# A gathered angle table, reordered steps around the cross attention, and a wait for the constants ahead of the second unit of a decoder layer

## The diff under test

The angles come from one gather by GpSimd, row by position, in place of the one-hot product: VectorE works out a row number in group 2, GpSimd gathers and scales. TensorE waits for the constants ahead of the second unit (`k` 0) in place of behind it. The context's hi and lo parts are made a few steps earlier in group 7. The second value projection is cut in halves, with the transposes of the normalised residual between them, and ScalarE's copy of the second rotated queries comes between the first and second exponential of the first cross group.

```diff
-ANGLES_GROUP, MASK_GROUP, CONTEXT_GROUP = 5, 6, 7
+POSITIONS_GROUP, MASK_GROUP, CONTEXT_GROUP = 2, 6, 7
-JOBS.insert(JOBS.index(("q", ANGLES_GROUP + 1)), ("angles", 0))
...
                 if (kind, g) == ("q", 1):
                     sp.dma_start(nw[:, :], norm_w).then_inc(norm_w_in, 16)
-                if (kind, g) == ("q", ANGLES_GROUP):
-                    sp.dma_start(pos_i[:, :], pos.partition_broadcast(P)).then_inc(pos_in, 16)
-                    sp.dma_start(table[:, :, :], rope_table).then_inc(table_in, 16)
+                    sp.dma_start(pos_i[:, :], pos.unsqueeze(1)).then_inc(pos_in, 16)
...
             nc.gpsimd.iota(diff_i[:, :], [[1, SEQ]], base=0, channel_multiplier=-1).then_inc(iota_done, 1)
+            pool.wait_ge(rows_done, 1)
+            nc.gpsimd.indirect_dma_start(angles[:, :], None, rope_table.rearrange("p c a -> (p c) a"),
+                                         bass.IndirectOffsetOnAxis(ap=row_i[:, 0:1], axis=0)).then_inc(angles_in, 16)
+            pool.wait_ge(angles_in, 16)
+            for c_dst, s_dst, scale in ((cos, sin, SM_SCALE), (cos_q, sin_q, 1.0)):
+                nc.gpsimd.tensor_scalar(c_dst[:, :], angles[:, 0:64], scale, None, ALU.mult).then_inc(angles_done, 1)
+                for half, sign in enumerate((-scale, scale)):
+                    nc.gpsimd.tensor_scalar(s_dst[:, half, :], angles[:, 64:128], sign, None, ALU.mult)\
+                        .then_inc(angles_done, 1)
...
                 silu(v_sb, ("v", g))
+                if g == CONTEXT_GROUP:
+                    act.wait_ge(ctx_in, 16)
+                    nc.scalar.activation(ctx_hi[:, :, :], ctx_raw[:, :, :], ACT.Copy).then_inc(ctx_hi_done, 1)
                 ahead(("gate", g))
...
-                if g == ANGLES_GROUP:
-                    act.wait_ge(angles_done, 1)
-                    angles = bank_of(("angles", 0))
-                    nc.scalar.activation(cos[:, :], angles[:, 0:64], ACT.Copy, scale=SM_SCALE)
...
-                if g == CONTEXT_GROUP:
-                    act.wait_ge(ctx_in, 16)
-                    nc.scalar.activation(ctx_hi[:, :, :], ctx_raw[:, :, :], ACT.Copy).then_inc(ctx_hi_done, 1)
...
-            def exps(i):
+            def exps(i, between=lambda: None):
                 act.wait_ge(max_done, i + 1)
                 for h in range(GROUP):
+                    if h == 1:
+                        between()
...
             for i in range(GROUPS):
-                if i >= 1:
+                if i == 1 or i >= 3:
                     qx_turned(i - 1)
...
-                if i >= 1:
+                if i == 1:
+                    exps(0, lambda: qx_turned(1))
+                elif i >= 2:
                     exps(i - 1)
...
-            def look_up_angles():
+            def rows_of_table():
                 dve.wait_ge(pos_in, 16)
                 link(nc.vector.tensor_scalar(pos_wrap[:, :], pos_i[:, :], 0.0, float(POSITIONS), ALU.is_lt, ALU.mult))
                 link(nc.vector.tensor_tensor(pos_f[:, :], pos_i[:, :], pos_wrap[:, :], ALU.add))
                 link(nc.vector.tensor_scalar(pos_f[:, :], pos_f[:, :], 0.0, float(POSITIONS - 1), ALU.max, ALU.min))
-                dve.wait_ge(consts_in, 16)
-                for c in range(4):
-                    last = nc.vector.tensor_scalar(onehot[:, c, :], pos_f[:, :], iota[:, c:c + 1], None, ALU.is_equal)
-                last.then_inc(onehot_done, 1)
+                for c in range(1, 4):
+                    link(nc.vector.tensor_scalar(past[:, c:c + 1], pos_f[:, :], float(P * c), float(1 - 4 * P),
+                                                 ALU.is_ge, ALU.mult))
+                link(nc.vector.tensor_scalar(past[:, 0:1], pos_f[:, :], 4.0, None, ALU.mult))
+                link(nc.vector.tensor_reduce(pos_f[:, :], past[:, :], AX.X, ALU.add))
+                nc.vector.tensor_copy(row_i[:, :], pos_f[:, :]).then_inc(rows_done, 1)
...
                 ahead(("gate", g))
-                if g == ANGLES_GROUP:
-                    look_up_angles()
+                if g == POSITIONS_GROUP:
+                    rows_of_table()
+                if g == CONTEXT_GROUP:
+                    dve.wait_ge(ctx_hi_done, 1)
+                    nc.vector.tensor_tensor(ctx_lo[:, :, :], ctx_raw[:, :, :], ctx_hi[:, :, :].bitcast(FP32),
+                                            ALU.subtract).then_inc(ctx_lo_done, 1)
...
-                wait_out_of_bank(dve, ("angles", 0))
+                dve.wait_ge(angles_done, 6)
...
                 project(("q", g), x_parts)
                 if g >= 1:
                     turn_z(g - 1)
+                if g == 0:
+                    pe.wait_ge(consts_in, 16)
                 project(("k", g), x_parts)
                 if g == 0:
-                    pe.wait_ge(consts_in, 16)
                     pe.wait_ge(x_hi_done, 1)
...
-                if g == ANGLES_GROUP:
-                    pe.wait_ge(onehot_done, 1)
-                    pe.wait_ge(table_in, 16)
-                    pe.wait_ge(bank_free(("angles", 0)), JOB["angles", 0] // PROJ_BANKS)
-                    for c in range(4):
-                        last = nc.tensor.matmul(bank_of(("angles", 0))[:, 0:P], onehot[:, c, :], table[:, c, :],
-                                                start=(c == 0), stop=(c == 3))
-                    last.then_inc(angles_done, 1)
                 times_v(g)
...
-            project(("vx", 1), ctx_parts)
+            project(("vx", 1), ctx_parts, 0)
...
             turn_x(1)
+            project(("vx", 1), ctx_parts, 1)
```

More of the change, by code:

```diff
@@ L224, in build @@
     scales = sb("scales", [P, 3])
-    pos_i = sb("pos_i", [P, SEQ], INT32)
+    pos_i = sb("pos_i", [P, 1], INT32)
+    pos_f = sb("pos_f", [P, 1])
+    pos_wrap = sb("pos_wrap", [P, 1])
+    past = sb("past", [P, 4])
+    row_i = sb("row_i", [P, 1], INT32)
     diff_i = sb("diff_i", [P, SEQ], INT32)
@@ L228, in build @@
     mask_i = sb("mask_i", [P, SEQ], INT32)
-    table = sb("table", [P, 4, P])
+    angles = sb("angles", [P, P])
     sq_sums = sb("sq_sums", [P, GROUPS])
@@ L255, in build @@
     mid_lo = [sb(f"mid_lo{n}", [P, KC, SEQ], FP32R, over=o) for n, o in enumerate(("y_lo0", "vx", "z"))]
-    pos_f = sb("pos_f", [P, SEQ], over="cosed")
-    pos_wrap = sb("pos_wrap", [P, SEQ], over="sined")
-    onehot = sb("onehot", [P, 4, SEQ], over="vx")
     mask_tmp = sb("mask_tmp", [P, SEQ], over="kx_t")
     assert place_at[0] <= nc.sbuf_usable_end, place_at[0]
-    ident, iota = cst[:, 0:P], cst[:, P:P + 4]
+    ident = cst[:, 0:P]
     acc = nc.alloc_psum_tensor("acc", [P, DIM], FP32)
@@ L273, in build @@
     x_in, ctx_in, res_in, pos_in, mask_in = (sem(n) for n in ("x_in", "ctx_in", "res_in", "pos_in", "mask_in"))
-    consts_in, table_in, norm_w_in, scales_in = (sem(n) for n in ("consts_in", "table_in", "norm_w_in", "scales_in"))
+    consts_in, norm_w_in, scales_in = (sem(n) for n in ("consts_in", "norm_w_in", "scales_in"))
     raw_in = [sem(f"raw_in{s}") for s in range(RING)]
@@ L299, in build @@
     yx_full_done = sem("yx_full_done")
-    onehot_done = sem("onehot_done")
+    rows_done = sem("rows_done")
+    angles_in = sem("angles_in")
     angles_done = sem("angles_done")
@@ L832, in _ @@
                     cap_of_mask()
[L833 to L836, removed]
             def rope_products(name, between=lambda: None):
```

## What the kernel has to compute

```
def attn(x):                      # linear attention with decay, 32 heads of 128
    q, k, v = silu(x @ qkv_w.T)                     # per head
    y = (q @ k.T * decay_causal) @ v
    y = norm_w * y * rsqrt(mean(y * y) + eps)       # over all 4096 columns
    return sigmoid(x @ gate_w.T) * y @ out_w.T

def xattn(x, ctx, pos, mask):     # 32 query heads, 8 key/value heads
    q, k, v = x @ Wq, ctx @ Wk, ctx @ Wv
    cos, sin = cos_t[pos], sin_t[pos]               # rope table of 512 positions
    q = q * cos + rotate_half(q) * sin
    k = k * cos + rotate_half(k) * sin
    s = where(mask == 0, -1e9, q @ k.T / sqrt(128))
    return softmax(s) @ v @ Wo

def ffn(x):                       # 512 -> 1376 -> 512, integer weights with scales
    return (silu(x @ w_gate.T * s_g) * (x @ w_up.T * s_u)) @ w_down.T * s_d

x = layernorm(x + attn(x))
x = layernorm(x + xattn(x, ctx, pos, mask))
x = layernorm(x + ffn(x))
```

## The kernel as it stood

| what | before |
|---|---|
| time, median of 3 runs | 278.09 us (277.23 to 295.25) |
| the profiled execution's own time | 275.91 us |
| its span, slowest core (core 6) | 274.1 us; all cores 270.3 to 274.1 us |
| TensorE (PE) busy | 256.7 us, 94% |
| VectorE (DVE) busy | 220.5 us, 80% |
| ScalarE (ACT) busy | 194.9 us, 71% |
| chain that ended last | PE 76%, DVE 8%, DMA 7%, ACT 4% |
| mean granted clock of TensorE, by core | 0.976 (core 6) to 0.995 |

### Profiler output for the unedited kernel

One profiled execution on the slowest core, in us unless ns is written; L12 is line 12 of the kernel. 1 busy time (PEld: TensorE's weight loads), 2 busy tenths in 40 slices (PEclk: granted clock), 3 DMA queues, 4 the chain that ended last, 5 costly groups with the idle time before them and its releaser, 6 DMA issues.

```text
span 274.1 us, 3502 instructions; the slowest of 8 cores (270.3 to 274.1 us)
## 1 busy us (share of the span) xinstructions
PE 256.7 (94%) x1221; PEld 199.7 (73%) x1221; DVE 220.5 (80%) x298; ACT 194.9 (71%) x339; POOL 0.4 (0%) x5
## 2 busy tenths in 40 slices
PE   5759699999999999999999999989999999999991
PEld 3327588888888888888888865757776778568981
DVE  2016499897997979979996787999899995699955
ACT  6735779594985949769796677377987535879630
POOL 0000000000000000000000000000000000000000
PEclk9797899999999999999999999999999999999997
DMA  5999999999999999999999969967477567373001
GB/s 69 313 309 313 350 340 340 350 350 335 344 341 317 350 335 345 331 323 344 330 325 304 318 191 342 314 243 239 139 257 282 220 249 260 106 292 129 2 0 38
DMA packets 12689, 73.19 MB, mean 267 GB/s; under 512 B 1664, under 2 KB 2304, under 8 KB 4736
## 3 DMA queue, kind: packets, MB, share of 16 engines
q1 hardware_dynamic: 12672, 72.97, 79.5%
HBM read 72.70 MB, written 0.26 MB: 266 GB/s over the span
## 4 chain that ended last, share of the span: by engine, by line
PE 76%; DVE 8%; DMA 7%; ACT 4%; SPq 3%; issue 2%; DVEq 0%; ACTq 0%
PE proj L1033 44%; PE acc L1033 15%; DMA raw<-weights 7%; PE turned_ps L1122 7%; DVE w_lo L670 3%; PE y_ps L1156 3%; SPq L381 3%; PE scores_ps L1144 2%; ACT w_hi L425 2%; PE scores_ps L1228 2%; PE y_ps L1243 2%; ACT pb L580 1%; DVE neg_max L906 1%; DVE x_res L950 1%; DVE pb L912 1%
## 5 line engine op out<-in xcount | busy, mean ns | idle before, releaser
L670 DVE TENSOR_TENSOR w_lo<-raw,w_hi 128x1024 fp32r<-128x1024 f32 (+2 forms) x120 | 138.8, 1202 | 21.6 <-ACT w_hi L425 21.6
L425 ACT ACTIVATE w_hi<-raw 128x1024 fp32r<-128x1024 f32 (+2 forms) x120 | 118.2, 1042 | 8.6 <-DMA raw<-weights 7.9
L1033 PE MATMUL proj<-w_hi,x_hi 128*128 128x512 f32 (+1 forms) x172 | 73.9, 430 | 3.3 <-DVE w_lo L670 3.0
L1033 PE MATMUL proj<-w_lo,x_hi 128*128 128x512 f32 (+1 forms) x172 | 67.8, 394 | 0.0
L1033 PE MATMUL proj<-w_hi,x_lo 128*128 128x512 f32 (+1 forms) x172 | 53.7, 394 | 0.0
L1033 PEld LDWEIGHTS proj<-w_hi,x_hi 128*128 128x128 f32 x172 | 33.0, 192 | 10.8 <-DVE w_lo L670 3.7
L1033 PEld LDWEIGHTS proj<-w_hi,x_lo 128*128 128x128 f32 x172 | 32.7, 191 | 7.2
L1033 PEld LDWEIGHTS proj<-w_lo,x_hi 128*128 128x128 f32 x172 | 33.0, 192 | 6.6 <-issue 1.4
L580 ACT ACTIVATE pb<-pb,neg_max 128x128 f32<-128x128 f32 x32 | 12.5, 392 | 10.1 <-DVE neg_max L906 10.1
L451 ACT ACTIVATE squares<-y_ps 128x512 f32<-128x512 f32 x8 | 4.8, 599 | 15.8 <-PE y_ps L1156 15.7
L1033 PE MATMUL proj<-raw,x_raw 128*128 128x512 f32 x24 | 12.2, 665 | 3.8 <-DMA raw<-weights 3.5
(11 more groups left out here) (160 smaller groups left out, 357.1 us busy)
## 6 DMA issues: line engine op xcount, KB each, us to landing
raw<-weights SPq DMA_DIRECT2D x56, 1024.0 KB, 10.4
raw<-ffn_weights SPq DMA_DIRECT2D x6, 1024.0 KB, 5.7
raw<-weights SPq DMA_DIRECT2D x8, 256.0 KB, 7.8
raw<-weights SPq DMA_DIRECT2D x4, 512.0 KB, 12.5
raw<-ffn_weights SPq DMA_DIRECT2D x2, 704.0 KB, 4.7
raw<-ffn_weights SPq DMA_DIRECT2D x1, 768.0 KB, 4.5
x_raw<-x_t SPq DMA_DIRECT2D x1, 256.0 KB, 2.9
table<-rope_table SPq DMA_DIRECT2D x1, 256.0 KB, 11.8
```

Of the source, the lines that this page charges most:

```text
L425: nc.scalar.activation(dst, src, ACT.Copy).then_inc(hi_done, 1)
L670: nc.vector.tensor_tensor(slot_rows(w_lo, n, rows), src, slot_rows(w_hi, n, rows).bitcast(FP32), ALU.subtract).then_inc(lo_done, 1)
L1033: ins = nc.tensor.matmul(bank, left, right, start=(first and m == 0), stop=(last and m == len(high + low) - 1))
```

## Expected

TensorE was taken to bound the kernel from 33 to about 176 us, weight transfers before that. 0.89 + 0.30 us and perhaps 0.2 us made about 1.4 us off 278.1 us; forecast 276.5 us, range 274.0 to 278.8 us.

## On the chip

The kernel now needs 0.84% less time.

| what | before | after |
|---|---|---|
| time, median of 6 runs | 277.62 us | 275.55 us |
| ratio of the changed kernel to the kernel before | | 0.9916, interval [0.9888, 0.9945] |
| the profiled execution's own time | 275.91 us | 276.28 us |
| its span, slowest core | 274.1 us (core 6) | 274.5 us (core 4) |
| spans of the other cores | 270.3 us and up | 268.9 us and up |

The account below looks back on a forecast made before the run.

Parts of the forecast that it names:

- The passes: Eight TensorE passes that looked the angles up, in the sixth group: removing them takes 0.89 us off the chain.
- ahead of 33 us the weight transfers set the pace: Weight transfers bound the start; from 33 to about 176 us TensorE runs almost without a gap.
- The split of the value projection: Second value projection: turning the residual between its halves should hide the copy costing 0.30 us of issue.
- things it didn't name: Unnamed smaller savings in the sum, perhaps 0.2 us.
- The exponentials: Rotated-query copy between the exponentials comes about 1 us of 1.34 us earlier; next transpose needs the softmax, so nothing counted.
- The pause: Constants land near 14.8 us, so the second unit starts some 1.5 us later; 3.00 us of idling before the third absorbs it.
- drop the clock: Strongest way to a slower end: lower clock makes the second unit's 4 us 7 us; end at 279.2 us.
- The nine small VectorE steps, the gather and GpSimd's scaling: Gather and nine tiny VectorE steps in the third group replace a like-length lookup in the sixth, off the path.

## Afterwards

### Why the time came out as it did, and which step of the prediction was off

The prediction gave 1.4 us of gain, the kernel gained about 2.3 us (0.9916 of before, interval 0.9888 to 0.9945). Direction and range held; one term was missing from the sum and another was too small. Two measures are used here: the mean span of a core (first to last instruction, over all cores and runs), which went from 273.5 to 270.9 us, and the time between marks on one core, the marks being the eight transposes of the gated result, one for each group of the first stage. The group that held the lookup lies between the fifth and the sixth.

**The main cause is that the gather took eight TensorE passes and 320 KB of loads out of the kernel.** Of the 2.6 us of mean span it is 1.5 us: with the whole old lookup kept and all else changed, the mean span was 272.4 us. The passes took 0.89 us of a stretch in which TensorE has no gaps on a core that isn't short of weights, and the group that held them went from 17.75 to 16.86 us on every core. With the passes alone put back (on a second chip, where the change itself was not run) the group was 17.75 us again on every core and nothing of it came back in the two groups behind. The loads (the 256 KB table and 64 KB of broadcast positions) stood in the weight queue. With the loads alone put back, unread, the mean span of a core rose from 270.9 to 272.3 us, and the time from 274.75 to 277.05 us. On a core that stalls nowhere the whole change is worth 1.4 us (237.1 to 235.7 us from the first mark to the end); in the mean of all cores the same way went from 238.2 to 235.9 us, and what goes beyond 1.4 us there was lost before by cores that stalled.

**The step that failed: "ahead of 33 us the weight transfers set the pace", and behind it TensorE alone.** That was read from the chain of the slowest core, which had no wait for weights between 33 and 176 us. Three of the other seven cores stalled there: from the sixth to the eighth gated transpose they took 33.50, 33.99 and 34.77 us where the undisturbed ones took 32.7 us, and after the change all eight took 32.65 to 32.69 us. A transfer therefore had a price in this stretch, and the prediction gave the removed loads none. The profile before had the warning: five units of 1 MB in the 16.87 us of a group are 5.24 MB / 16.87 us = 311 GB/s, and the page shows the DMA engines at 90% or more in every slice of the first stage, at mostly 310 to 350 GB/s. What 320 KB more cost can be estimated from the 338 GB/s that the slowest core of the run with the loads put back moved from 119 to 154 us: 0.33 MB / 338 GB/s = 1.0 us; measured as a mean over cores it was 1.4 us, with 0.5 to 3.7 us on the four cores that stalled in the profile and nothing on the others. Why single cores lose more than 1.0 us was not settled. The loads are not all of it either: with the loads gone, one core of eight still took 33.4 us for this stretch in the kernel without the pause, and one 33.5 us in the kernel with the value projection in one piece. The Trainium skill, page "HBM Reference", section "Specifications (TRN2)", says that the two cores of a domain share its bandwidth and gets to about 358 GB/s for each; the traces agree: in stretches of seven microseconds from 119 to 154 us the cores of both kernels moved 312 to 356 GB/s.

**The passes (predicted: 0.89 us, as TensorE has no gaps): size right, condition missed.** The 0.89 us were read rightly from the chain. They count in full only for a core whose weights keep ahead: with the loads kept, the mean span with the passes (272.42 us) and without them (272.33 us) is the same within 0.1 us. That a stalled core reaches its waits earlier without the passes, and waits longer there, would fit this, but no trace shows it.

**The split of the value projection (predicted: 0.30 us): mechanism right, term too small.** The prediction counted the 0.30 us of issue that the copy of the transposed residual left open. From the eighth gated transpose to the first cross scores the gain is 0.46 us in the mean (20.52 to 20.06 us), and with the projection in one piece again 0.49 us were lost there (20.55 us) and 0.53 us of mean span. On the slowest cores, the next pass of TensorE starts 0.35 us after the transposes of the residual do, where it started 0.90 us after them, and 0.11 us of that are lost again at the end of the second half. From the last output product of the first stage, the first unit of the cross attention begins 0.43 us earlier (8.89 to 8.46 us), and from there to the first scores another 0.07 us go (8.41 to 8.34 us).

**Luck in the sum.** That a core without stalls gained just the predicted 1.4 us is in part luck: 0.89 + 0.46 + 0.06 us by the marks, where the prediction had 0.89 + 0.30 us and 0.2 us for things it didn't name. The forecast of 276.5 us is also 0.2 us below what this sum gives (278.1 - 1.4 = 276.7 us).

**The exponentials (predicted: the copy comes earlier, and nothing is gained): right but for 0.06 us.** The copy of the second rotated queries comes earlier, and the second cross scores begin 4.31 us after the first (175.80 to 180.11 us) where they began 5.20 us after them (175.38 to 180.58 us), but the next transpose waits for the softmax. The timeline of the changed kernel, core 4:

```profile
179.21 0.58 ACT L457 ACTIVATE qx_t<-turned_ps 128x512 f32<-128x512 f32 x1
...
180.11 1.05 PE L1229 MATMUL scores_ps<-kx_t,qx_t 128*128 128x128 f32 x8
...
181.93 0.66 PE L1129 MATMUL turned_ps<-cst,pb 128*128 128x128 f32 x4 [0.77 <-DVE pb L919]
```

The scores are done near 181.2 us, and the transpose still starts at 181.93 us, after 0.77 us of idling for VectorE. From the first cross scores to that transpose it is 6.14 us where it was 6.20 us, in the mean of the cores.

**The pause (TensorE's wait for the constants ahead of the second unit; predicted: the second unit some 1.5 us later, absorbed ahead of the third): right that it is absorbed.** On the slowest core TensorE stands still for 0.94 us, and its wait for the third unit shrinks to 0.55 us. The forecast of the shift was rough: the constants landed 10.0 us after their issue there, not 8.4 us, and the first unit ended at 15.5 us, where the prediction had 13.5 us and called that the middle of a stretch whose middle is 12.9 us. Without the pause the changed kernel had the same mean span (270.91 against 270.90 us), and put alone into the kernel before it gave 1.0008 [0.9984, 1.0033]. It doesn't spare the stretches at the lower clock either: before, five cores had a mean granted clock under 1 in some stretch between 20.6 and 41 us, after it four had. Nor did it drop the clock, as the prediction feared: on the slowest core the second unit ran its eight passes in 3.70 us with a granted clock of 1.00 (the first took 6.11 us), and the lower level came behind the 3.00 us wait that ended at 32.21 us (granted clock 0.50 from 33 to 37.2 us), as it had on the slowest core before behind 2.26 us.

**The nine small VectorE steps, the gather and GpSimd's scaling: right that they are off the path.** The third group, which holds the VectorE steps, takes 16.86 to 17.17 us (mean 16.91 us), against 16.85 to 16.87 us before. On the slowest core the gather lands 6.8 us after its issue and a scaling of 128x64 on GpSimd takes 0.36 to 1.45 us, but the result is first read some 75 us later.

**What stays open:** the kernel that kept the one-hot lookup and had all other parts of the change gained 1.1 us of mean span, of which the split and the exponentials account for 0.55 us. The earlier context parts, to which the prediction gave no term, are the candidate. In the kernel before, TensorE waited for the context's low part on just the three cores that stalled (0.4, 0.6 and 0.9 us), and in no kernel with the parts moved did a core wait for it. The chain of one of the three, core 2 (start us, us, what), shows the two steps standing behind a late weight transfer:

```profile
137.07 12.54 DMA raw<-weights
...
149.64 1.06 ACT w_hi L425
150.70 0.53 ACT ctx_hi L540
...
151.25 0.70 DVE ctx_lo L835
...
151.99 1.66 PE proj L1033 x6
```

So a part of the gain from the sixth to the eighth gated transpose may belong to the context's move and not to the loads. The move was not run by itself, and how much it is stays open.

### What to carry to other kernels

Look at every core before calling a stretch bound by one engine: the chain of the slowest core can be clean where three others wait for weights, and all of them compete to be the last one. Where a stream runs near its rate (here 311 GB/s needed of some 338 GB/s moved), a side load can have a price even if nobody waits for that load, and compute taken away can pay less than its length: here 0.89 us of passes were worth 0.1 us of mean span while the loads stayed. With spans that differ by 4 to 6 us from core to core, compare mean spans and times between marks, not one slowest core.

### What was not expected of the hardware

Two chips differed: the same kernel took 277.7 us on one and 275.7 us on the other, and in the one profile of the kernel before with the pause alone, taken on the second chip, only two cores were longer than 32.8 us from the sixth to the eighth gated transpose (32.89 and 33.85 us). And 320 KB of extra loads cost single cores 0.5 to 3.7 us, up to more than three times what their size would take at the measured rate.
